# Pair products that alternate between row halves, and five weight pieces in flight

## The edit

Three things are changed. A set of pair products was 8 matmuls on one half of TensorE's rows (partitions 0 to 63 or 64 to 127); it now takes 4 groups of samples from each half, in turn, those of the second half into the next PSUM bank, and the copies read both banks. From piece 8 on, SyncE asks for a piece when the one five before it has landed, not the one three before it. Gather number `at` (from 6 on) waits for piece 3 + 5 (at - 6) // 6, not 3 + 3 (at - 6) // 4.

```diff
-IN_FLIGHT = 3
+FEW_UP_TO, FEW, IN_FLIGHT = 8, 3, 5
...
+        def set_part(rows, g, s):
+            whole = set_slices(g)[rows, :].rearrange("p (h j c) -> p h j c", h=2, c=P)
+            return whole[:, :, :, FIELDS * s:FIELDS * (s + 1)]
+
+        def gram_part(rows, g):
+            t, part = divmod(g, 2)
+            whole = gram[rows, 2 * RUN * t:2 * RUN * (t + 1), :].rearrange("p (h e j) f -> p h e j f", h=2, e=2)
+            return whole[:, :, part]
...
             for n, (k, cs) in enumerate(PIECES):
-                if n >= IN_FLIGHT:
-                    piece_loaded(sp, n - IN_FLIGHT)
+                in_flight = FEW if n < FEW_UP_TO else IN_FLIGHT
+                if n >= in_flight:
+                    piece_loaded(sp, n - in_flight)
...
-                        piece_loaded(pool, FREE_PIECES + 3 * (at - FREE_GATHERS) // 4)
+                        piece_loaded(pool, FREE_PIECES + 5 * (at - FREE_GATHERS) // 6)
...
             def pair_products(g):
+                t, part = divmod(g, 2)
...
-                t, h = divmod(g, 2)
-                for j in range(RUN):
-                    rows = slice(K * h, K * (h + 1))
-                    last = nc.tensor.matmul(set_slices(g)[:, P * j:P * j + SIDES * FIELDS],
-                                            by_row[rows, t, SIDES * j:SIDES * (j + 1), :].rearrange("p s f -> p (s f)"),
-                                            by_row[rows, t, SIDES * j:SIDES * (j + 1), 0:FIELDS],
-                                            start=True, stop=True)
+                for j in range(RUN // 2):
+                    for h in range(2):
+                        rows = slice(K * h, K * (h + 1))
+                        four = by_row[rows, t, SIDES * (RUN // 2 * part + j):SIDES * (RUN // 2 * part + j + 1), :]
+                        to = RUN // 2 * P * h + P * j
+                        last = nc.tensor.matmul(set_slices(g)[:, to:to + SIDES * FIELDS],
+                                                four.rearrange("p s f -> p (s f)"), four[:, :, 0:FIELDS],
+                                                start=True, stop=True)
                 last.then_inc(gram_made, 1)
...
-                    of = set_slices(g)[rows, :].rearrange("p (m c) -> p m c", c=P)[:, :, FIELDS * s:FIELDS * (s + 1)]
-                    last = nc.scalar.copy(gram[rows, RUN * g:RUN * (g + 1), :], of)
+                    last = nc.scalar.copy(gram_part(rows, g), set_part(rows, g, s))
...
-                    of = set_slices(g)[rows, :].rearrange("p (m c) -> p m c", c=P)[:, :, FIELDS * s:FIELDS * (s + 1)]
-                    last = nc.vector.tensor_copy(gram[rows, RUN * g:RUN * (g + 1), :], of)
+                    last = nc.vector.tensor_copy(gram_part(rows, g), set_part(rows, g, s))
```

## The computation

```
z     = emb_tables[field, x_sparse]              # [1024, 26, 64] gathered rows
gram  = einsum('bik,bjk->bij', z, z)             # per sample, 26 x 26
inner = gram[:, iu, ju]                          # the 325 pairs i < j
x     = concat([x_dense, z.reshape(1024, 26 * 64), inner])   # 2002 columns
h     = relu(x @ w1 + b1)                        # w1 is [2002, 2002]
out   = sigmoid(h @ w2 + b2)                     # [1024, 1]
```

## The kernel as it stood

| | us |
|---|---|
| three runs | 85.93 (median), 85.02, 90.9 |
| the profiled execution | 85.01, span 83.2 on its slowest core |
| cores' spans | 80.5 to 83.2 |
| PE, DVE, ACT, POOL busy | 68.6, 53.2, 41.7, 29.5 |
| DMA | 18.09 MB, mean 217 GB/s over the span |

### Its profile

The page is one execution under the profiler, slowest core; times in us unless marked ns, Lnnn a source line. Parts: engine busy times, 40 slices in busy tenths (PEclk is TensorE's granted clock), DMA queues, the critical chain, the costliest instruction groups (busy, mean ns, idle before and its releaser), DMA issues.

```text
span 83.2 us, 898 instructions; the slowest of 8 cores (80.5 to 83.2 us)
## 1 busy us (share of the span) xinstructions
PE 68.6 (82%) x284; PEld 47.8 (57%) x284; DVE 53.2 (64%) x100; ACT 41.7 (50%) x69; POOL 29.5 (35%) x31
## 2 busy tenths in 40 slices
PE   0599759926999999997996089969999998899990
PEld 0243123405788888884883055548979885658860
DVE  5910006786587885938763456955399997979970
ACT  6000045546455647454960699392796615397001
POOL 0187734878787854887880000000000000000000
PEclk9999995696599999999999999999999999999999
DMA  0697899999999989899968579996998738910000
GB/s 6 89 273 253 227 285 303 294 279 267 294 189 308 201 263 358 220 350 136 242 213 334 212 196 323 280 339 166 334 349 218 208 92 150 365 81 0 0 0 0
DMA packets 6040, 18.09 MB, mean 217 GB/s; under 512 B 1267, under 2 KB 1364, under 8 KB 6036
## 3 DMA queue, kind: packets, MB, share of 16 engines
q1 hardware_dynamic: 5204, 17.19, 69.2%
q0 software_dynamic: 832, 0.85, 7.0%
HBM read 18.04 MB, written 0.00 MB: 217 GB/s over the span
## 4 chain that ended last, share of the span: by engine, by line
DMA 51%; PE 18%; DVE 15%; ACT 11%; issue 2%; SPq 1%; ACTq 0%; DVEq 0%
DMA w_raw<-w 51%; DVE w_lo L256 11%; PE sums L379 9%; PE side L347 8%; ACT w_hi L420 7%; DVE weighed L566 3%; ACT by_row L445 3%; SPq L284 1%; PE side L406 1%; ACT x_hi L431 1%; DVE x_lo L561 1%; SPq L271 0%; ACT y L470 0%; ACT x_hi L460 0%; PE side L357 0%
## 5 line engine op out<-in xcount | busy, mean ns | idle before, releaser
L256 DVE TENSOR_TENSOR w_lo<-w_raw,w_hi 128x1024 fp32r<-128x1024 f32 (+3 forms) x32 | 35.6, 1133 | 21.9 <-ACT w_hi L420 21.9
L420 ACT CAST w_hi<-w_raw 128x1024 fp32r<-128x1024 f32 (+3 forms) x32 | 30.6, 979 | 6.9 <-DMA w_raw<-w 6.8
L313 POOL DMA_INDIRECT z<-emb,idx x24 | 26.8, 1115 | 10.3 <-issue 5.9
L379 PE MATMUL sums<-w_hi,x_hi 128*128 128x512 f32 (+3 forms) x60 | 20.8, 423 | 7.2 <-ACT w_hi L420 3.8
L379 PE MATMUL sums<-w_lo,x_hi 128*128 128x512 f32 (+3 forms) x60 | 20.0, 409 | 0.4 <-DVE w_lo L256 0.3
L379 PE MATMUL sums<-w_hi,x_lo 128*128 128x512 f32 (+3 forms) x60 | 19.3, 397 | 0.0
L379 PEld LDWEIGHTS sums<-w_hi,x_hi 128*128 128x128 f32 (+1 forms) x60 | 10.5, 196 | 11.5 <-ACT x_hi L431 4.2
L379 PEld LDWEIGHTS sums<-w_lo,x_hi 128*128 128x128 f32 (+1 forms) x60 | 11.0, 193 | 5.1 <-DVE w_lo L256 3.2
L379 PEld LDWEIGHTS sums<-w_hi,x_lo 128*128 128x128 f32 (+1 forms) x60 | 11.6, 193 | 2.5
L401 PE MATMUL sums<-ident 128*128 128x512 f32 x8 | 6.7, 1013 | 3.1 <-DVE ident L497 3.1
L431 ACT CAST x_hi<-x_turned 128x128 fp32r<-128x128 f32 x12 | 3.0, 296 | 10.5 <-DVE x_turned L511 10.5
(11 more groups left out here) (34 smaller groups left out, 25.3 us busy)
## 6 DMA issues: line engine op xcount, KB each, us to landing
w_raw<-w SPq DMA_DIRECT2D x14, 512.0 KB, 5.7
w_raw<-w SPq DMA_DIRECT2D x14, 489.0 KB, 5.9
w2b<-w SPq DMA_DIRECT2D x1, 1001.0 KB, 6.4
w_raw<-w SPq DMA_DIRECT2D x3, 192.0 KB, 5.0
by_row<-w SPq DMA_DIRECT2D x1, 512.0 KB, 6.1
by_row<-w SPq DMA_DIRECT2D x1, 489.0 KB, 7.6
z<-emb,idx POOLq DMA_INDIRECT x24, 6.0
w_raw<-w SPq DMA_DIRECT2D x1, 174.8 KB, 4.3
```

Source lines behind the costliest of these rows:

```text
L256: return compute.tensor_tensor(w_lo[0:rows_of(k), split_slot(k), columns(n)], w_raw[0:rows_of(k), raw_slot(k), columns(n)], w_hi[0:rows_of ...
L313: pool.indirect_dma_start(out=z[:, g, m, :], out_offset=None, in_=emb, in_offset=bass.IndirectOffsetOnAxis(ap=idx[:, at:at + 1], axis=0), ...
L379: last = nc.tensor.matmul(sums[c][:, 0:WIDTH[c]], x[0:rows, k - 1, :], w[0:rows, split_slot(k), COL[c]:COL[c] + WIDTH[c]], start=False, st ...
L420: nc.scalar.copy(w_hi[0:rows_of(k), split_slot(k), columns(n)], w_raw[0:rows_of(k), raw_slot(k), columns(n)]).then_inc(w_hi_done, 1)
```

## Forecast, written ahead of the run

Weight pieces were taken to bound the kernel up to about 54 us, and pair products on PE behind 56.6 us. 85.4 - 1.5 (products) - 1.0 (five in flight) = 82.9 us, range 80.6 to 85.4.

## Timing with the edit

The kernel now needs 3.4% more time.

| | before | after |
|---|---|---|
| median of five runs, us | 85.93 | 88.22 |
| lowest and highest, us | 84.77, 90.9 | 87.49, 89.33 |
| profiled execution, us | 85.01 | 87.49 |
| span of its slowest core, us | 83.2 | 85.7 |
| spans of the eight cores, us | 80.5 to 83.2 | 83.2 to 85.7 |

After the change the kernel takes 1.034 times the time of before (95% interval 1.023 to 1.044): it is slower. The ratio is taken over the fast executions of each kernel alone (three before, two after), and so it is not the ratio of the two medians.

The account below looks back on a forecast made before the run.

Parts of the forecast that it names:

- The products take half the time: In the two blocks of pair products on TensorE, alternating halves overlap and save 1.7 us per block, 3.4 us in all.
- 1.5 us of it reach the end: Of the products' 3.4 us, VectorE's remaining work lets the first tail transpose and the end come about 1.5 us earlier.
- The kernel waits for pieces up to 54 us: Up to about 54 us the kernel waits for weight pieces, one w_raw transfer taking 9.35 us just before 46.84 us.
- Five in flight bring 1.0 us: From piece 8 on, five pieces fill DMA gaps; 1.0 us taken of some 4 us of PE idle, with wide doubt.
- The strongest way to the other side: Five pieces slow each other and the gathers, eating the products' gain: 86.9 us; slower by over 2% had chance 0.08.

## Afterwards

### Why the prediction was wrong

The main cause of the slower time: with five weight pieces in flight from piece 8 on, single transfers take longer. The small gathers of embedding rows land later, and so do the pieces themselves, and the groups of fields that VectorE turns (transposes) between the pieces are turned later. With the alternating products, the old gather count and five pieces in flight, the last group of fields was turned at 55.2 us, and VectorE waited 5.9 us for gathered rows; with the same products and three in flight, on the same chip, it was 52.7 us and 0.4 us (medians of the cores). The times of the two, 88.97 and 86.68 us, point the same way, but the first spread from 86.68 to 89.5 us. The sixth and last group, behind which all else is a fixed order of work, is turned at 52.2 us before the change and at 54.9 us after it, and VectorE's wait for gathered rows rose from 0.4 to 5.4 us. The time goes by the slowest core: there that turn came 3.2 us later (53.0 and 56.2 us), the stretch from it to the end was 0.7 us shorter (30.2 and 29.5), and the difference of 2.5 us is the one between the spans, 83.2 and 85.7 us.

Point by point:

- **The products take half the time: nearly right.** On a core at full clock the first pair of sets, 32 matmuls, went from 3.39 us to 1.97 us, and to 2.33 us where the granted clock was 0.81. The Trainium skill, page "TensorEngine Tiling (Array Packing)", section "Key Properties", says that tiles work independently and can run LdWeights and Matmul in parallel; the trace agrees, with 62 ns per instruction instead of 106.
- **1.5 us of it reach the end: nearly right at full clock.** From the last turn to the first tail transpose it is 14.8 instead of 16.2 us, and from that turn to the end 28.9 instead of 30.2: 1.4 and 1.3 us. Where the granted clock was 0.81, as on the slowest core after the change, only 0.7 us are left; the forecast did not count with that. Why not more: TensorE itself saves 1.4 us in the first block and 0.8 us in the second, and between VectorE's copies of the second set and those of the last two stand two splits, so that this distance is 3.14 us on core 5 before and after. The Trainium skill, page "TensorEngine Tiling (Array Packing)", section "PSUM Bottleneck", warns that tiling speeds up TensorE but not the emptying of PSUM; the trace agrees: a copy on VectorE took 0.38 us before and after, and in the second block TensorE waited 0.34 us for one.
- **The kernel waits for pieces up to 54 us: wrong.** In the chain of waits of the kernel before, the last wait for a piece ends at 46.84 us, and all from there to 56 us is ScalarE and VectorE. The sixth group is turned 6.7 to 6.9 us after the fifth on most cores of every kernel that was run (8.0 at most), whatever the pieces do. Faster pieces had little to win there.
- **Five in flight bring 1.0 us: the step that failed.** They cost time instead: the last group was turned 2.7 us later in the median and 3.2 us later on the slowest core. The pieces as a stream did get faster: the last weight request but the closing w2 was out at 65.0 us instead of 67.6 on the slowest cores. Each piece, though, took 8.0 instead of 6.2 us on core 5, a gather 6.7 instead of 5.9, and the longest gather of each of cores 4 to 7 took 9.4 to 11.5 us instead of 7.0 to 8.9. A group is turned only when the slowest of its four gathers has landed. The forecast named the gathers that share the queues, but put no cost on them. A mean rate was the wrong measure; the latency of each transfer, the small ones above all, was the right one.
- **The strongest way to the other side, named with 86.9 us, is in the main what happened**: five pieces slow each other and the gathers, in two delays of 1.5 us each. It was given 0.08. The last group came 2.7 us late in all, near those 3.0. The products' gain of 1.5 us that it sets against them came out at 0.7 us on the slowest core, at its lower clock.

What the new count does: with the products and the new count, but three pieces in flight, the last group came 0.4 us later than with the products alone. It adds little, if anything, and is not the cause. That five pieces do harm without the new products and without the new count was tried too: the kernel before with nothing but five in flight turned its second group at 27.8 us and its last at 54.1, with 4.9 us of waits for gathered rows. By time that run is weak, 89.79 us beside 87.85 with the lowest runs only 0.1 us apart. That the harm follows the transfers that meet the five pieces is shown by moving it: with five in flight from piece 16 only, and the new products, the second group is back at 24.7 us and the fifth is late instead (47.0 against 45.7 us with the products alone). The last was then still turned at 54.0 us in the median, but at 54.8 on the slowest core, and the time was 86.54 us beside 87.85 of before.

The granted clock is a companion. In the profile after, cores 0 to 3 had a mean clock of 0.82 to 0.84, but core 5, at 0.96 in both profiles, shows the same late turns: the last at 52.43 before and at 54.35 us after. Its span grew by only 0.6 us (82.6 to 83.2), as 1.3 us of the products' gain reached its end. And with the products, five in flight and the old count, all cores had 0.90 to 0.96, and the last turn was still at 55.2 us.

Two things stay open. When each gather was asked for two weight pieces earlier, under five in flight and with the new products, VectorE's waits for them fell to 0.5 us and the fifth and last group were turned at 45.7 and 52.5 us, as with three in flight; so the waits for gathers made those turns late. But the second group stayed at 27.4 us, on five of eight cores without any wait for a gather, and the slowest core turned its last group only at 57.0 us, where ScalarE waited 10.8 us for pieces. The time, 87.76 us (85.95 to 88.82) beside 86.68 of the products alone (85.78 to 87.48), can't be told from either side. Why pieces come late on one core and not on another, no run shows. Nor does a run show by what path the pieces hold up a gather. The Trainium skill, page "DMA: Bandwidth & Descriptors", section "Queues, rings and completion order", says that a semaphore's increment lands only after every earlier write of that DMA engine, across its queues. By that, more data in flight would delay a gather's signal even where its rows are there; no run here separates the two.

### What to carry to other kernels

Here more large transfers in flight raised the rate of the stream a little and the latency of everything in it and beside it; before deepening a stream, list the small transfers that run with it and how much slack each has, from issue to the instruction that waits. An engine that finishes a block sooner gives back only as much as the reader's fixed order of work lets it: look for what stands in the reader's queue between the two uses. Read the chain of waits to its end before naming one limit for a whole stretch. And as the time is that of the slowest core, look at that core's last turn beside the median: the two can move apart.

### What the runs showed of the hardware

A gather of 32 KB beside three pieces of half a megabyte took 5.9 to 6.0 us from issue to landing in the median and 7.0 to 8.9 us at most (cores 4 to 7 before the change); beside five it took 6.7 to 6.8 us and 9.4 to 11.5 us (the same cores after it). On core 4 after the change one gather took from 36.95 to 47.94 us, and TensorE, with nothing to do from 45.8 to 49.9 us, came back at the lower of its two clock levels (1.2 GHz). The timeline of PE and the stretches of that core (window: us, then busy and instructions of PE, PEld, DVE, ACT and POOL, then granted clock, DMA share, GB/s):

```profile
45.20 0.61 PE L391 MATMUL sums<-w_lo,x_hi 128*128 128x512 f32 x2
49.90 1.19 PE L391 MATMUL sums<-w_hi,x_hi 128*128 128x512 f32 x2 [4.08 <-ACT w_hi L432]
```

```profile
40.00:45.00 5.00, 5.00 (x25) 4.11 (x24) 3.49 (x3) 2.97 (x7) 1.73 (x3) 1.00 0.92 231
46.00:49.00 3.00, 0.00 (x0) 0.00 (x0) 0.87 (x4) 0.69 (x3) 1.37 (x2) 0.86 1.01 304
50.00:54.00 4.00, 4.00 (x11) 3.19 (x12) 2.63 (x3) 3.52 (x6) 0.00 (x0) 0.50 0.76 249
```

Two matmuls of a piece take 1.19 us there instead of 0.6. On this core that cost nothing up to the products: the sixth turn followed the fifth by 6.7 us and the products the sixth turn by 3.65 us, as on cores at full clock. On core 6 it did cost: its granted clock was 0.63 from 56 to 60 us, where the products stand, VectorE waited 1.31 us for them, and the first tail transpose came 16.2 us behind the last turn instead of 14.8. So a low clock behind a wait is paid where TensorE is the one that others wait for.

Matmuls of 64 rows that alternate between the two halves of the array, each half with its own bank of PSUM, ran at 62 ns per instruction at full clock (32 in the 1.97 us from 58.00 to 59.97 on core 5), where those that stay on one half ran at 106 ns.
